# Cutting the unused rows of the last node tile out of the transposes and the narrow products of a graph kernel's first sweep

## What was changed

Both loops over the tiles of a chunk now take each tile's true number of rows, `nr`: 128, or 20 for tile 21. For the tile of 20 rows a transpose reads 20 partitions, has a stationary block of 20 x 128 and streams a 20 x 20 corner of the identity in place of 128 columns; a narrow product has 20 stationary columns in place of 128 and writes 20 PSUM partitions. Only the fourth tile of the last chunk is affected: 22 transposes and 44 narrow products. The number of instructions, the waits and the loads stay as they are.

```diff
-                for r in range(tiles_in(c)):
-                    ins = PE.transpose(psT[n % 2][0:kp(t), r * R:(r + 1) * R],
-                                       ablk[:, ld.buf, r, (t % 4) * R:(t % 4) * R + kp(t)], ident)
+                for r, nr in enumerate(rows_in(c)):
+                    ins = PE.transpose(psT[n % 2][0:kp(t), r * R:r * R + nr],
+                                       ablk[0:nr, ld.buf, r, (t % 4) * R:(t % 4) * R + kp(t)], ident[0:nr, 0:nr])
                 ins.then_inc(s["transposed"], 1)
...
                 for m, lo, wide_u in ((Mp, 0, 2 * H0), (Mm, H0, 2 * H0 + 1)):
-                    for r in range(tiles_in(c)):
-                        ins = PE.matmul(bank(be)[:, r * 21:(r + 1) * 21].rearrange("p (s h) -> p s h", s=3)[:, :, 0:wide_u],
-                                        m[0:k, n % 2, r * R:(r + 1) * R], ub[0:k, t, :, lo:lo + wide_u],
+                    for r, nr in enumerate(rows_in(c)):
+                        ins = PE.matmul(bank(be)[0:nr, r * 21:(r + 1) * 21].rearrange("p (s h) -> p s h", s=3)[:, :, 0:wide_u],
+                                        m[0:k, n % 2, r * R:r * R + nr], ub[0:k, t, :, lo:lo + wide_u],
                                         start=False, stop=t == T - 1, skip_group_check=True)
                 ins.then_inc(s["mm_done"], 1)
```

## The computation

```python
def gat_head(h, node_adj, edge_adj, W, a):
    hW = h @ W
    hp = (node_adj > 0).astype(hW.dtype) @ hW
    hm = (node_adj < 0).astype(hW.dtype) @ hW
    e_plus = leaky_relu(concatenate([hp, hm], axis=1) @ a, ALPHA)[:, 0]
    e_minus = leaky_relu(concatenate([hm, hp], axis=1) @ a, ALPHA)[:, 0]
    att = where(edge_adj > 0, e_plus[None, :], NEG_INF)
    att = where(edge_adj < 0, e_minus[None, :], att)
    return softmax(att, axis=1) * edge_adj @ hW

node_support = node_adj_norm @ h          # adj without its diagonal
edge_output = gru_cell(node_support, h, ...)
edge_support = mean over 3 heads of gat_head(h, node_adj_norm, edge_adj_norm, ...)
node_output = gru_cell(edge_support, h, ...)
x = layernorm(x + de * edge_output + dn * node_output)
# three more adjacency layers follow on the same adj
```

## The kernel as it stood

| | |
|---|---|
| time before, median of 3 runs | 2240.17 us (2235.6 to 2241.45) |
| the profiled execution's own time | 2235.6 us |
| its span | 2233.9 us |
| PE busy | 2085.2 us, 93% |
| PEld busy | 1147.5 us, 51% |
| DVE busy | 1555.3 us, 70% |
| ACT busy | 949.6 us, 43% |
| granted TensorE clock, mean | 0.97 of full speed |

### Its profile

The page is one execution under the profiler, slowest core; times in us unless marked ns, Lnnn a source line. Parts: engine busy times, 40 slices in busy tenths (PEclk is TensorE's granted clock), DMA queues, the critical chain, the costliest instruction groups (busy, mean ns, idle before and its releaser), DMA issues.

```text
span 2233.9 us, 26319 instructions
## 1 busy us (share of the span) xinstructions
PE 2085.2 (93%) x9738; PEld 1147.5 (51%) x9747; DVE 1555.3 (70%) x2623; ACT 949.6 (43%) x1459; POOL 115.9 (5%) x169
## 2 busy tenths in 40 slices
PE   7999998799999998799999999998999987999996
PEld 4556665344444454355555534556999962222232
DVE  4665558787877667643778854444899947879987
ACT  3222226787878677765222210001021237534342
POOL 0000000000000000000001010000010040002011
PEclk9999999899999999999999999999999988999997
DMA  7665644454544455543000034450100115323231
GB/s 232 220 205 186 218 139 181 169 193 159 199 164 164 161 179 188 190 146 114 0 1 0 0 104 124 131 134 16 59 25 20 38 41 194 91 82 89 71 86 39
DMA packets 133167, 265.56 MB, mean 119 GB/s; under 512 B 15258, under 2 KB 62904, under 8 KB 130200
## 3 DMA queue, kind: packets, MB, share of 16 engines
q1 hardware_dynamic: 114712, 234.50, 33.2%
q10 hardware_dynamic: 18324, 29.34, 3.5%
HBM read 220.43 MB, written 43.36 MB: 118 GB/s over the span
## 4 chain that ended last, share of the span: by engine, by line
PE 60%; DVE 22%; ACT 12%; issue 4%; DMA 2%; SPq 1%; POOL 0%; DVEq 0%; ACTq 0%; POOLq 0%
PE banks L1034 12%; PE banks L1085 9%; PE banks L937 9%; PE banks L1150 8%; PE banks L1119 6%; PE banks L1161 4%; ACT arena L1266 4%; DVE arena L1658 3%; DVE arena L2013 3%; PE banks L926 3%; ACT arena L1302 2%; DVE arena L2085 2%; PE banks L978 2%; PE banks L849 2%; DVE arena L1741 1%
## 5 line engine op out<-in xcount | busy, mean ns | idle before, releaser
L1034 PE MATMUL banks<-arena 128*128 128x512 f32 (+2 forms) x1512 | 594.6, 550 | 48.3 <-DVE arena L1741 48.3
L1034 PEld LDWEIGHTS banks<-arena 128*128 128x128 f32 x1512 | 283.1, 192 | 349.0 <-issue 268.3
L1741 DVE TENSOR_TENSOR arena<-arena 128x1536 f32<-128x1536 f32 (+4 forms) x132 | 201.8, 1529 | 174.6 <-ACT arena L1302 146.4
L2085 DVE SCALAR_TENSOR_TENSOR arena<-arena 128x1024 f32<-128x1024 f32 (+3 forms) x264 | 293.7, 1181 | 33.0 <-PE banks L1161 25.8
L1150 PE MATMUL banks<-arena 128*64 128x512 f32 (+3 forms) x1056 | 222.5, 561 | 13.0 <-DVE arena L2085 12.9
L1119 PE MATMUL banks<-arena 128*124 128x129 f32 (+2 forms) x1936 | 219.3, 275 | 10.5 <-DVE arena L2013 10.3
L1119 PEld LDWEIGHTS banks<-arena 128*124 128x124 f32 (+2 forms) x1936 | 216.3, 187 | 13.5 <-issue 7.3
L937 PE MATMUL banks<-arena 128*128 128x512 f32 (+4 forms) x528 | 222.5, 543 | 0.2 <-ACT arena L1207 0.2
L1085 PE MATMUL banks<-arena 128*128 128x512 f32 (+4 forms) x528 | 207.6, 547 | 5.0 <-DVE arena L1842 3.7
L1658 DVE CUSTOM_DVE_ANT_0 arena<-arena 128x2708 f32<-128x2708 bf16 (+1 forms) x66 | 196.3, 2975 | 4.4 <-DVE arena L1652 3.3
L1295 ACT ACTIVATE arena<-arena 128x512 f32<-128x512 f32 (+4 forms) x264 | 162.2, 660 | 79.8 <-PE banks L1034 76.4
(11 more groups left out here) (223 smaller groups left out, 2201.1 us busy)
## 6 DMA issues: line engine op xcount, KB each, us to landing
arena<-hw_rows SPq DMA_DIRECT2D x126, 384.0 KB, 3.2
arena<-adj_T SPq DMA_DIRECT2D x126, 256.0 KB, 3.3
arena<-in_adj SPq DMA_DIRECT2D x17, 1354.0 KB
arena<-in_adj SPq DMA_DIRECT2D x42, 512.0 KB
adj_T<-arena ACTq DMA_DIRECT2D x63, 256.0 KB, 2.2
arena<-adj_T SPq DMA_DIRECT2D x84, 192.0 KB, 3.1
arena<-in_adj SPq DMA_DIRECT2D x15, 1024.0 KB
arena<-in_adj SPq DMA_DIRECT2D x15, 768.0 KB
```

Of the source, the lines that this page charges most:

```text
L1034: ins = PE.matmul(bank(2 * (c % 2) + f)[:, 0:wid(c)], hs[0:R, m % 3, h * D + f * P:h * D + (f + 1) * P], E[0:R, n % 3, h, 0:wid(c)], start ...
L1741: V.tensor_tensor(e, e, a, ALU.mult).then_inc(s["p_ok"], 1)
L2085: V.scalar_tensor_tensor(PM3[0:k, n % 3, h, 0:w], r3_bc[0:k, h, c * WW:c * WW + w], smalls[0:k, 4, h * T + t:h * T + t + 1], mask3[0:k, n ...
```

## A guess before measuring

TensorE was taken as the bound in the last chunk; savings of about 0.01 + 0.02 = 0.03 us a unit, 0.7 us in 22 units, gave 2240.17 - 0.7 = 2239.5 us, between 2234 and 2245.

## On the chip

Change in run time: +0.58%.

The changed kernel took 2252.03 us (median of 4 runs, 2250.96 to 2253.24) beside 2240.37 us for the kernel before (4 runs, 2235.6 to 2241.45): a ratio of 1.0058, with a 95% interval of 1.0044 to 1.0073. It is slower by about 12 us, outside the predicted range. The profiled spans differ by as much: 2246.4 and 2233.9 us.

What follows compares the result with a forecast made beforehand.

Steps and rivals of the forecast that it cites:

- the bound in the stretch that the change touches: Last chunk of the sweep: TensorE busy for all 10.00 us of a 10 us stretch, VectorE 5.21, ScalarE 2.48.
- the saving at nearly nothing: Transposes of a unit: the wide product's 128-column load keeps the slot at nearly 0.11 us, saving about 0.01 us.
- 0.02 us a unit on the short narrow products: Two short narrow products of a unit: still streaming 18 or 21 columns, they may save 0.01 us each.
- the changes of shape: About six a unit, between 20-row and 128-row blocks: might break the overlap of load and stream, up to 0.05 us each.
- the way to a slower kernel: Broken overlap in 22 units adds 22 x 0.3 = 6.6 us, giving 2246.8 us; slower by over 0.3%: chance 0.05.
- the transposes with 20 stationary columns: Cutting stationary columns to 20 while 128 stream took four transposes only from 0.48 to 0.44 us, so small gain expected.

## Review

### Why the prediction was wrong

The main cause of the 12 us: TensorE does not start the load of a stationary block (the operand that is held in its array) during the matmul before it when the block's rows or columns fall into another size class (up to 64, against over 64) than the last one's. The load starts late, and that costs about 0.1 us a time: a narrow product follows the last by 0.10 to 0.11 us at such a change and by 0.025 us elsewhere. The change puts blocks of 20 between blocks of 128 and so brings six such changes into each of 22 units: into and out of the short narrow product, once for each mask, and into and out of the short transpose. A unit (the work on one tile of source columns in the last chunk) went from 2.04 to 2.65 us, 0.61 us more or 0.10 us a change, and 22 x 0.61 = 13.4 us agrees with what was measured (11.7 us; ratio 1.0058, interval 1.0044 to 1.0073, which is 10 to 16 us). With one of the two cuts alone the unit lost 0.36 us to four changes (narrow products) or 0.25 us to two (transposes), 0.09 and 0.12 us a change. That the size class is the cause was shown by giving the short product 20 to 128 columns in one kernel: the narrow products took 0.58 us a unit at 64 columns and 0.22 at 72, and with the rows of the short transpose changed in the same way, transposes and wide product together took 2.12 us at 64 rows and 1.835 at 72. That the number of changes sets the cost was shown by placing the two short products side by side: with two changes in place of four, and the same products, the loss of the unit fell from 0.36 to 0.19 us.

Point by point:

- The prediction held TensorE to be the bound in the stretch that the change touches. Right: it was busy for all of it before and after, and what the units lost the stretch lost (12.4 us between its first and its last narrow products).
- It put the saving at nearly nothing, since a weight load of 128 columns lies beside the transpose that is cut and then sets the slot. This holds only while the size class doesn't change: with 72 rows in place of 128, transposes and wide product together took 1.835 us against 1.83. In the changed kernel itself it fails, since there the load of the wide product no longer started beside the short transpose but with its own matmul, and with the transposes cut alone the two groups took 2.08 us.
- It put 0.02 us a unit on the short narrow products as a gain. Wrong: two of them with 20 columns cost 0.36 us a unit, as the same cut alone showed (2245.21 us beside 2239.5, ratio 1.0029). Even without the change of class a shorter block doesn't gain: with 72 or 96 columns the unit's narrow products were 0.02 and 0.04 us slower than with 128.
- The step that failed is the one that left the changes of shape out of the sum. They were named as the way to a slower kernel, with the right number of six a unit, but priced at "up to 0.05 us" each, which no row had shown, so that they could add 6.6 us at most; a kernel slower by over 0.3%, or 6.7 us, was given 1 chance in 20. They cost 0.10 us each, in every unit, and account for the loss.

That such changes cost time stood in the trace of the kernel before. Its last unit is the only one of the chunk whose stationary blocks have 20 rows, and its timeline (start us, duration us, what) reads:

```profile
315.73 0.35 PE L946 MATMUL banks<-arena 128*128 128x18 bf16 x8
316.01 1.62 PE L937 MATMUL banks<-arena 20*128 20x404 f32 x4
317.47 0.35 PE L946 MATMUL banks<-arena 20*128 20x18 bf16 x8
```

From eight narrow products of 128 rows to the wide product of 20 rows it is 0.28 us, where the same eight take 0.20 us when 128 rows follow; and the wide product takes 1.46 us there, with its first matmul's load uncovered, where it takes 1.36 us elsewhere. One change to 20 rows cost 0.08 + 0.10 = 0.18 us. Part of this could come from the order, since no transposes stand between the two groups here. At the end of the chunk before, of three tiles, they do:

```profile
270.61 0.30 PE L946 MATMUL banks<-arena 128*128 128x18 bf16 x6
270.76 0.63 PE L926 MATMUL banks<-arena 128*128 128x128 f32 x4
271.33 1.55 PE L937 MATMUL banks<-arena 20*128 20x384 f32 x4
272.72 0.30 PE L946 MATMUL banks<-arena 20*128 20x18 bf16 x6
272.95 0.66 PE L926 MATMUL banks<-arena 128*128 128x128 f32 x4
273.44 1.52 PE L937 MATMUL banks<-arena 128*128 128x404 f32 x4
```

On the way into the 20 rows the four transposes take 0.57 us for 0.48 and the wide product 1.39 for 1.30 (267.54 to 268.84); on the way out the six narrow products take 0.23 us for 0.15 and the transposes 0.49 for 0.48. That is 0.27 us for two changes. Both places would have given more than the 0.10 us that a change cost in the changed kernel, so they show a loss and not its exact size. The prediction looked instead at the transposes with 20 stationary columns just before (four in 0.44 us), saw no cost, and put none into its sum. Those fp32 transposes are an exception: between blocks of 128 the trace shows no stall into or out of them, while bf16 products with 20 columns stall each time. They behave like blocks of full width: in the changed kernel the narrow products that end on a block of 20 columns take 0.54 us ahead of these transposes too (326.88 to 327.42), as they do ahead of transposes of 128 columns. Transposes with 20 rows do stall. The Trainium skill, "TensorEngine Tiling (Array Packing)", Restrictions, says that column tiling disables the transpose mode for fp32 input. If these transposes stay at full width for that reason, which is a guess, no stall is to be expected; the trace agrees.

What stays open: with the transposes cut alone the trace has 5.0 to 5.5 us more in the 22 units, and the timed ratio of 1.0011 (1.0001 to 1.0021) gives 2.5 us, at most 4.7. With the narrow products alone, and with both, trace and time agree within the interval. Whether TensorE runs empty at a change, or the load is held back by something else, the traces don't show.

### What to carry to other kernels

Cutting a stationary block of TensorE to its valid rows or columns is no saving in itself. If the cut takes it to 64 or less between blocks of 128, each step in or out of it cost about 0.1 us here, more than a whole narrow product (0.025 us); leave the padding in. If the small blocks can't be avoided, put them next to each other: that halved the loss of the narrow products here (2242.57 us beside 2238.31 with the padding), but didn't remove it. Where a size will change, look in the trace of the kernel before for a place that already has such a change, and compare the start-to-start times there with those of other units; here that showed 0.14 to 0.18 us a change where 0.10 came of it.

### What the runs showed of the hardware

- A change of size class with bf16 blocks of 128 rows and 20 or 128 columns made the next matmul follow the last by 0.10 to 0.11 us in place of 0.025 us. The stall rose a little with the columns of the small block: the narrow products of a unit took 0.55 us at 20 columns and 0.58 at 64.
- No stall of this kind was seen at 72 and 96 columns or rows, nor between fp32 transposes of 20 stationary columns and 128 rows and blocks of 128 columns.
- Between fp32 products of 64 and of 32 stationary columns, in the last layer of the kernel before, the step took 0.53 us in place of 0.43, so that a change between these sizes costs about 0.1 us too.
- A bf16 block of exactly 128 columns was quicker than one of 72 or 96: two blocks of 72 or 96 columns among eight made the group 0.02 and 0.04 us longer.
